# Wide attention: the next block's queries and keys made together in 64x64 tiles at the block border, sums and values in one stretch

### What does this kernel compute?

```python
def _L1_attn_ref(query, Wq, Wk, Wv, Wp, bp):        # query (2048 tokens here as one sequence, 128)
    scale = 1.0 / jnp.sqrt(jnp.asarray(64, query.dtype))
    q = jnp.einsum('bnd,hde->bhne', query, Wq) * scale
    k = jnp.einsum('bmd,hde->bhme', query, Wk)
    v = jnp.einsum('bmd,hde->bhme', query, Wv)
    logits = jnp.einsum('bhne,bhme->bhnm', q, k)
    attn = jax.nn.softmax(logits, axis=-1)
    out = jnp.einsum('bhnm,bhme->bnhe', attn, v)
    out = jnp.swapaxes(out, -1, -2).reshape(B, N, E * H)
    return jnp.dot(out, Wp) + bp
...
x = x + _L1_attn_ref(_layernorm(x, axis=-1), ...)
```

### Which lines change?

Queries and keys are computed as 64x64 products of half the contraction each. Turn 0 makes one half of both right after step 0's scores, ahead of the first weighing; turn 1 adds the other half after it. Queries go to PROJ, keys to EPI, and ScalarE copies both after the exponential of step 2. Values are made after step 3, directly behind the sums, and copied after the exponential of step 6; the projection moves from step 9 to step 8. In the last four blocks, which make no keys, queries are one 128x128 product as before, placed ahead of the first weighing.

```diff
--- before.py
+++ after.py
@@ -1318,6 +1318,7 @@
         shift = sb("shift", [P, 2, TPC, P])
 
         q_proj, k_proj, v_proj = sem("q_proj"), sem("k_proj"), sem("v_proj")
+        first_half = sem("q_and_k_first_half")
         q_out, k_out, v_out = sem("q_out"), sem("k_out"), sem("v_out")
         score_done, exp_done, pv_done, summed = sem("score_done"), sem("exp_done"), sem("pv_done"), sem("summed")
         total_ready, acc_copied, sums_done, inverse_ready = (sem("total_ready"), sem("acc_copied"), sem("sums_done"),
@@ -1348,14 +1349,14 @@
                 bank = 2 * (n % RING)
                 nc.scalar.activation(probs[:, n % PROBS, :, :], ps[:, bank:bank + 2, :], ACT.Exp, scale=SCALE)\
                     .then_inc(exp_done, 1)
-                if j == 3 and more_q:
+                if j == 2 and more_q:
                     act.wait_ge(q_proj, it + 1)
                     nc.scalar.activation(q_rows[:, (it + 1) % 2, :], ps[:, PROJ, :], ACT.Copy).then_inc(q_out, 1)
-                if j == 7 and more_kv:
+                if j == 2 and more_kv:
                     act.wait_ge(k_proj, it + 1)
-                    nc.scalar.activation(k_rows[:, (pair + 1) % 2, qc * CH:(qc + 1) * CH], ps[:, PROJ, :], ACT.Copy)\
+                    nc.scalar.activation(k_rows[:, (pair + 1) % 2, qc * CH:(qc + 1) * CH], ps[:, EPI, :], ACT.Copy)\
                         .then_inc(k_out, 1)
-                if j == 12 and more_kv:
+                if j == 6 and more_kv:
                     act.wait_ge(v_proj, it + 1)
                     nc.scalar.activation(values[:, (pair + 1) % 2, qc * TPC:(qc + 1) * TPC, :], ps[:, PROJ, :], ACT.Copy)\
                         .then_inc(v_out, 1)
@@ -1480,6 +1481,9 @@
                 pe.wait_ge(total_ready, it + 1)
                 if it > 0:
                     pe.wait_ge(x_added, it)
+                later = it if guarded else it + 1
+                if later < NI - NCH:
+                    pe.wait_ge(k_out, later + 1)
                 for s in range(2):
                     last = nc.tensor.matmul(ps[half(s), EPI, :], k.ones[:, 0:D], weight_sum[:, s, :],
                                             start=True, stop=True)
@@ -1493,22 +1497,44 @@
                                             wp[:, it // NCH, :], start=True, stop=True)
                 last.then_inc(out_done, 1)
 
+            def banks_free(it):
+
+                if it > 0:
+                    pe.wait_ge(v_out, min(it, NI - NCH))
+                done = it if guarded else it - 1
+                if done > 0:
+                    pe.wait_ge(x_added, done)
+
+            def next_queries_and_keys(it, turn):
+
+
+                q_pair, q_cols = (it + 1) // NCH, slice((it + 1) % NCH * CH, ((it + 1) % NCH + 1) * CH)
+                k_pair, k_cols = it // NCH + 1, slice(it % NCH * CH, (it % NCH + 1) * CH)
+                if turn == 0:
+                    banks_free(it)
+                else:
+                    pe.wait_ge(first_half, it + 1)
+                for c in range(2):
+                    r = (c + turn) % 2
+                    ins = nc.tensor.matmul(ps[half(c), PROJ, :], w_all[half(r), 0, 2 * q_pair + c, :],
+                                           k.xnT[half(r), q_cols], start=(turn == 0), stop=(turn == 1))
+                if turn == 1:
+                    ins.then_inc(q_proj, 1)
+                for c in range(2):
+                    r = (c + turn + 1) % 2
+                    ins = nc.tensor.matmul(ps[half(c), EPI, :], w_all[half(r), 1, 2 * k_pair + c, :],
+                                           k.xnT[half(r), k_cols], start=(turn == 0), stop=(turn == 1))
+                ins.then_inc(k_proj if turn else first_half, 1)
+
             def next_queries(it):
                 pair, qc = (it + 1) // NCH, (it + 1) % NCH
-                if it > 0:
-                    pe.wait_ge(v_out, min(it, NI - NCH))
+                banks_free(it)
                 nc.tensor.matmul(ps[:, PROJ, :], w_all[:, 0, 2 * pair:2 * pair + 2, :], k.xnT[:, qc * CH:(qc + 1) * CH],
                                  start=True, stop=True).then_inc(q_proj, 1)
 
-            def next_keys(it):
+            def next_values(it):
                 pair, qc = it // NCH + 1, it % NCH
                 pe.wait_ge(q_out, it + 1)
-                nc.tensor.matmul(ps[:, PROJ, :], w_all[:, 1, 2 * pair:2 * pair + 2, :], k.xnT[:, qc * CH:(qc + 1) * CH],
-                                 start=True, stop=True).then_inc(k_proj, 1)
-
-            def next_values(it):
-                pair, qc = it // NCH + 1, it % NCH
-                pe.wait_ge(k_out, it + 1)
                 for i in range(TPC):
                     t = qc * TPC + i
                     last = nc.tensor.matmul(ps[:, PROJ, i * P:(i + 1) * P], k.xnT[:, t * P:(t + 1) * P],
@@ -1550,17 +1576,19 @@
                     pe.wait_ge(exp_done, n + 1)
                     if n + RING < (TOTAL if not guarded else (it + 1) * NT):
                         scores(n + RING)
+                    if j == 0 and more_kv:
+                        next_queries_and_keys(it, 0)
+                    elif j == 0 and more_q:
+                        next_queries(it)
                     weigh(n)
-                    if j == 1 and more_q:
-                        next_queries(it)
+                    if j == 0 and more_kv:
+                        next_queries_and_keys(it, 1)
                     if j == 3 and it > 0 and not guarded:
                         sums(it - 1)
-                    if j == 5 and more_kv:
-                        next_keys(it)
-                    if j == 9 and it > 0 and not guarded:
+                    if j == 3 and more_kv:
+                        next_values(it)
+                    if j == 8 and it > 0 and not guarded:
                         project(it - 1)
-                    if j == 10 and more_kv:
-                        next_values(it)
                 if guarded:
                     sums(it)
                     project(it)
```

### What does the profiler show before the change?

How to read it: one execution, slowest core, us unless ns; L and a number is a source line. 1 busy time by engine, 2 the same in 40 slices (tenths; PEclk the granted TensorE clock), 3 DMA queues, 4 the chain that set the end, 5 groups by cost and what they waited for, 6 DMA issues and landing times. The chain is left out here.

```text
span 2076.3 us, 33452 instructions
## 1 busy us (share of the span) xinstructions
PE 1871.6 (90%) x14116; PEld 770.5 (37%) x14116; DVE 1179.1 (57%) x1672; ACT 1194.7 (58%) x1379; POOL 44.7 (2%) x43
## 2 busy tenths in 40 slices
PE   2988998998887598899999999999999999999968
PEld 1862222222222385633333333333333333333336
DVE  4582222222221657746666666666666666767776
ACT  1318999999998232365555555555555555555542
POOL 2002000000000200010000000000000000000000
PEclk7999999999999799999999999999999999999989
DMA  5000000000000002000000000000000000000000
GB/s 136 1 1 1 1 1 1 1 1 1 1 1 1 1 1 43 1 2 1 1 1 1 1 1 1 1 1 1 1 1 1 1 1 1 1 1 1 1 1 21
DMA packets 21067, 12.53 MB, mean 6 GB/s; under 512 B 10928, under 2 KB 18736, under 8 KB 20912
## 3 DMA queue, kind: packets, MB, share of 16 engines
q1 hardware_dynamic: 20912, 10.32, 2.0%
HBM read 9.27 MB, written 1.05 MB: 5 GB/s over the span
## 5 line engine op out<-in xcount | busy, mean ns | idle before, releaser
L1349 ACT ACTIVATE s_a_probs<-banks 128x1024 f32<-128x1024 f32 x512 | 524.1, 1024 | 436.0 <-PE banks L1447 436.0
L1474 PE MATMUL banks<-s_a_probs,s_a_values 64*64 64x512 f32 x4096 | 532.7, 591 | 21.1 <-DVE s_a_weighted L1390 21.1
L1447 PE MATMUL banks<-s_a_q_rows,s_a_k_rows 64*64 64x512 f32 x4096 | 539.0, 597 | 2.1 <-PEq L1172 1.8
L1417 DVE TENSOR_TENSOR s_a_part_sum<-s_a_probs,s_a_part_sum 128x1024 f32<-128x1024 f32 x384 | 450.6, 1219 | 118.6 <-ACT s_a_probs L1349 118.6
L948 ACT ACTIVATE s_a_probs<-banks 128x1024 f32<-128x1024 f32 x512 | 475.4, 1071 | 19.4 <-PE banks L1033 19.4
L1054 PE MATMUL banks<-s_a_probs,s_a_v_strip 128*32 128x512 f32 x2048 | 274.1, 607 | 0.3 <-ACT s_a_probs L948 0.3
L1474 PEld LDWEIGHTS banks<-s_a_probs,s_a_values 64*64 64x64 f32 x4096 | 153.5, 133 | 314.1 <-issue 265.4
L1447 PEld LDWEIGHTS banks<-s_a_q_rows,s_a_k_rows 64*64 64x64 f32 x4096 | 141.8, 132 | 279.6 <-issue 192.9
L1033 PE MATMUL banks<-s_a_q_rows,s_a_k_rows 32*128 32x512 f32 x1024 | 130.7, 498 | 59.5 <-ACT s_a_probs L948 48.2
L1394 DVE RECIPROCAL s_a_inverse<-banks 128x512 f32<-128x512 f32 x32 | 107.4, 3356 | 129.5 <-PE banks L1484 129.5
L1033 PEld LDWEIGHTS banks<-s_a_q_rows,s_a_k_rows 32*128 32x128 f32 x1024 | 49.2, 182 | 274.6 <-ACT s_a_probs L948 267.5
(11 more groups left out here) (354 smaller groups left out, 1591.7 us busy)
## 6 DMA issues: line engine op xcount, KB each, us to landing
t_w_all<-in_L_ffn_w_dram SPq DMA_DIRECT2D x1, 2048.0 KB, 9.2
x_tokens<-in_L_attn_x_dram SPq DMA_DIRECT2D x4, 256.0 KB, 3.9
t_w_all<-in_L_ffn_w_dram SPq DMA_DIRECT2D x2, 512.0 KB, 6.1
out_dram<-x_tokens SPq DMA_DIRECT2D x4, 256.0 KB, 2.3
t_b_all<-in_L_ffn_b_dram SPq DMA_DIRECT2D x1, 512.0 KB, 8.3
a_w_all<-in_L_attn_Wq_dram SPq DMA_DIRECT2D x1, 512.0 KB, 4.8
a_w_all<-in_L_attn_Wk_dram SPq DMA_DIRECT2D x1, 512.0 KB, 7.1
a_w_all<-in_L_attn_Wv_dram SPq DMA_DIRECT2D x1, 512.0 KB, 7.8
```

What stands on the lines that cost most here:

```text
L1349: nc.scalar.activation(probs[:, n % PROBS, :, :], ps[:, bank:bank + 2, :], ACT.Exp, scale=SCALE)\
L1417: nc.vector.tensor_tensor(part_sum[:, j % 2, :, :], probs[:, (it * NT + j) % PROBS, :, :], other, ALU.add)\
L1447: ins = nc.tensor.matmul(ps[half(c), bank, :], k_rows[half(s), par, kt * P + D * c:kt * P + D * (c + 1)], q_rows[half(s), it % 2, :], star ...
L1474: last = nc.tensor.matmul(ps[half(s), ACC + r, :], values[half(r), pair % 2, j, half(s)], probs[half(r), n % PROBS, s, :], start=(j == 0), ...
```

### What were the times without the change?

| | before |
|---|---|
| median of 3 executions | 2080.55 us |
| profiled execution, its own time | 2078.01 us |
| its span in the trace | 2076.3 us |
| TensorE (PE) busy | 1871.6 us, 90% |
| ScalarE (ACT) busy | 1194.7 us, 58% |
| VectorE (DVE) busy | 1179.1 us, 57% |
| mean granted TensorE clock | 0.974 |

### What was predicted before the run?

TensorE was taken to bound the wide attention. Savings of 1.9 us in 27 blocks, 1.05 in the first and 2.4 in three queries-only blocks sum to 54.8 us, giving 2026 us, range 2018 to 2052.

### What happened to the run time?

New time over old: 0.9759, so faster.

The kernel is faster: 2030.84 us, median of four executions (2028.38 to 2031.11), against 2080.3 us, a ratio of 0.9759 with a 95% interval of 0.9744 to 0.9774.

What follows compares the result with a forecast made beforehand.

Steps and rivals of the forecast that it cites:

- TensorE bounds the stage, and its arithmetic stays: Wide attention: TensorE sets the pace, its groups of scores and weighing starting 0.86 us apart without a pause.
- Turn 0 fits into the idle time at the block border: Block border: the first weighing starts 1.72 us after the scores instead of 0.86; turn 0 (0.86) lies in that wait.
- The sum after the change: Per block, projection aside: queries, keys, sums, values and border cost about 3.85 us after the change, 5.75 before.
- A change of tiling in and out costs 0.35 us, and turns need none: Inserted queries cost 1.21 us, 0.86 work and 0.35 tiling change; turn 1 costs 0.86 and needs no change.
- Sums with values cost 0.86 + 0.86 + 0.35, at most 0.1 more between their shapes: Sums and values in one stretch: 0.86 us each, one 0.35 tiling change, at most 0.1 more between shapes.
- The sum: Whole gain: 1.9 us in 27 blocks, 1.05 in the first, some 0.8 in three queries-only blocks, 54.8 us.
- ScalarE's two copies stay hidden: ScalarE: two copies (1.2 us) replace 0.69 us idle; the exponential comes about 0.6 us late, TensorE needs it later.
- The rival, that the half-contraction tiles wouldn't run side by side: Turns: tiles run one by one, 3.4 us a turn, about 2170 us; only pairs serialising, near 2074; slower 0.05.

### Why was the prediction right, and where its sum was too large?

The forecast was 2026 us (2018 to 2052), faster; measured were 2030.84. The mechanism was right in the main, and the gain was sized 11% too large: 54.8 us forecast, 49.5 us between the medians. The term that was too small is the cost of the sums and values in one stretch.

The main cause of the gain is that TensorE, which sets the pace of the wide attention, spends less time between products of the same cost. About half is idle time filled, about a third changes of tiling that queries and keys no longer need, and a small rest the joining of sums and values. Undone one at a time: with both turns (the two half-contraction steps that make queries and keys) put behind the first weighing the kernel took 2056.65 us, 25.8 us more; with queries and keys as full-array products in the same places 2048.7 us, 17.9 more; with the values in a stretch of their own 2034.96 us, 4.1 more. The three make 47.8 of the 49.5 us.

- **TensorE bounds the stage, and its arithmetic stays.** Right. Groups of scores and weighing still start 0.86 us apart, and each turn takes 0.86 us. The block went from 34.48 to 32.74 us.
- **Turn 0 fits into the idle time at the block border, where the first weighing waits for VectorE.** Right: the first weighing starts 1.72 us after the scores in both kernels. The sum after the change let the border cost nothing beyond that, though the one before it had 0.91 us there (0.86 of waiting and 0.05 more). The 0.05 stays: the first weighing takes 0.91 us to the next group, and its weight loads begin only when VectorE releases it (0.71 us without a load, to the start of the weighing).
- **A change of tiling in and out costs 0.35 us, and turns need none.** Right for queries and keys. Made as full-array products in the same two places, they cost 0.66 us a block more than the turns: about two times 0.35, less the border's 0.05, which is already among them.
- **Sums with values cost 0.86 + 0.86 + 0.35, at most 0.1 more between their shapes.** This is the term that missed. The two measured 2.25 us, 0.53 of it beyond the arithmetic, where at most 0.45 were allowed. Sums are 128x64 products and values 128x128, so the stretch holds three changes of shape, not two: 0.11 us into the sums, 0.15 from sums to values (1.01 less 0.86), 0.22 out of the values and 0.05 in the first group of scores behind them. Joined, the two save 0.16 us a block (1.16 + 1.25 apart in the kernel before, 2.25 together), where the forecast had 0.25 to 0.35. With the values made in 128x64 products, too, the two fell to 2.04 us and the kernel to 2023.5 us. That edit takes away the third change and the wider products at once. The rows allow an estimate of each: standing apart, with two changes of shape each, values cost 0.07 to 0.09 us more than sums (1.24 against 1.17 in one kernel, 1.25 against 1.16 in the other), which goes with the wider products; the other 0.12 to 0.14 of the 0.21 us are the third change.
- **The sum.** An ordinary block saves 1.74 us, not 1.9. About 0.12 of the difference is sums and values, 0.05 the border, and 27 times 0.16 is 4.3 us. The first block saved 0.71 us (31.20 before, 30.49 after, from the scores of its first step to its last ones) and not 1.05, as it makes no sums that the values could join. The three blocks with queries alone saved 0.9 each (32.02 us before, 31.11 after) and not 0.8, which makes up for it. Together that is the 50.3 us that the attention gained, against 54.8.
- **The rest of the time.** The profiled execution had 3.4 us more outside the attention's exponentials, 2.1 of them ahead of it, where the granted clock from 850 to 900 us was 0.86 instead of 0.90. Part of this is the execution that was profiled: that of the kernel before was 2.3 us below its median (2078.01 against 2080.3), and between the medians only 0.8 us separate the whole (49.5) from the attention (50.3). The change touches nothing outside the attention. The four kernels made from the changed one show 0.86 there as well; what sets the clock lower wasn't tried.
- **ScalarE's two copies stay hidden.** Right, and the delay was smaller than forecast: 0.1 us instead of 0.6, since the copies start 0.49 us apart and the first starts early.
- **The rival, that the half-contraction tiles wouldn't run side by side.** It fell: 0.86 us a turn, not 3.4 and not 1.7, though two row halves write one bank at once. The Trainium skill, in TensorEngine Tiling (Array Packing), section Gotcha 1: PSUM Pressure, says that different row tiles cannot access the same PSUM bank simultaneously. Here they do, in different partitions, with no time lost (0.86 us), and the measurement decides.

The Trainium skill, in TensorEngine Tiling (Array Packing), section Key Properties, states: "Changing tiling mode (not just tile) drains the TensorE". What the traces show agrees: the loads for the new shape come with no lead (0.81 us without a load ahead of them), where within one shape they run 0.43 us ahead of their group. They give the price, too: a round trip from the 64x64 tiles costs 0.31 us for 128x64 products and 0.35 for one 128x512 product of the full array.

### What carries over to other kernels?

Count the tile shapes along TensorE's order of work, not only the places where the shape differs from the main loop's. Two odd products put side by side saved 0.16 us a block while their shapes differed and 0.37 (1.16 + 1.25 less 2.04) once both had the narrower one, and here even twice as many narrower instructions were the better buy (2023.5 against 2030.84 us). Small products with free choice of place belong first into the wait at a block border, in the shape of the work around them; each 0.86 us of idle time filled paid in full, 30 times. Price an inserted product by the starts of its neighbours, less the ordinary spacing, since its own duration in the trace hides what the change costs.

### What did the runs show of the hardware that was not expected?

- A change between 128x64 and 128x128 products costs 0.12 to 0.14 us (an estimate from the costs of sums and values apart, joined, and joined in one shape: 1.16 + 1.25, 2.25 and 2.04 us), somewhat under half of a round trip from 64x64 to 128x64 and back (0.31 us).
- What leaves a stretch matters too. Scores follow 128x64 products after 0.97 us where the loads of these ran ahead and after 1.01 where they didn't (the sums alone), 128x128 products of 128 columns after 1.08 and one of 512 columns after 1.05 or 1.06, each with 0.86 us of arithmetic.
- Weight loads without a lead go with 0.05 us more. A group whose eight loads come in one run at its own start takes 0.91 us to the next instead of 0.86, whether its loads waited for VectorE (the weighing at 1230.68) or stood behind a change of shape (the scores at 1207.06), and with or without idle time on TensorE ahead of it. From sums to values in one shape it is 0.91 as well, and there, too, the first loads of the sums had no lead.
